# Attention and feed-forward layer on eight cores: new positions of weight work and tail tiles, keys projected in halves, and exponentials over two adjacent PSUM banks in the last ten steps

**Profiler page.** The page is one execution under the profiler, slowest core; times in us unless marked ns, Lnnn a source line. Parts: engine busy times, 40 slices in busy tenths (PEclk is TensorE's granted clock), DMA queues, the critical chain, the costliest instruction groups (busy, mean ns, idle before and its releaser), DMA issues.

```text
span 312.0 us, 7431 instructions; the slowest of 8 cores (306.1 to 312.0 us)
## 1 busy us (share of the span) xinstructions
PE 284.3 (91%) x2349; PEld 164.9 (53%) x2349; DVE 232.3 (74%) x355; ACT 206.3 (66%) x407; POOL 116.9 (37%) x152
## 2 busy tenths in 40 slices
PE   3876999999977999998999999988999999898984
PEld 3732655535454554554555554544555554556974
DVE  1789987887786557898899998887889852581455
ACT  1168796333455447998989989877988868564061
POOL 8234550300000024888585581785268600200000
PEclk9999999999998558999999999999999999999999
DMA  5980356416697700000000002001000000000001
GB/s 129 328 284 34 83 161 169 97 34 145 176 196 139 151 1 3 9 28 4 19 18 21 2 3 67 4 3 41 28 4 0 2 3 2 2 2 2 1 34 36
DMA packets 13413, 19.24 MB, mean 62 GB/s; under 512 B 1920, under 2 KB 6848, under 8 KB 13376
## 3 DMA queue, kind: packets, MB, share of 16 engines
q1 hardware_dynamic: 13088, 18.69, 23.0%
q10 hardware_dynamic: 288, 0.08, 0.2%
HBM read 14.05 MB, written 4.46 MB: 59 GB/s over the span
## 4 chain that ended last, share of the span: by engine, by line
PE 58%; DVE 10%; issue 7%; DMA 6%; ACT 6%; POOL 5%; SPq 5%; DVEq 0%; POOLq 0%; ACTq 0%
PE bank L646 17%; PE bank L627 11%; PE wide L567 7%; PE bank L508 4%; DVE maxes L985 3%; ACT ring L1320 3%; DMA k_parts<-k_split 3%; DVE stats L903 2%; SPq L1685 2%; DMA gate_all<-gate 2%; DMA own<-x_own 2%; PE bank L532 2%; PE bank L519 2%; PE wide L609 1%; PE bank L609 1%
## 5 line engine op out<-in xcount | busy, mean ns | idle before, releaser
L985 DVE TENSOR_REDUCE maxes<-wide 128x2 f32<-128x1024 f32 x128 | 155.2, 1225 | 28.5 <-PE wide L567 27.2
L1320 ACT ACTIVATE ring<-bank 128x512 f32<-128x512 f32 x231 | 125.4, 598 | 32.4 <-PE bank L627 21.0
L567 PE MATMUL wide<-keys,queries 50*128 50x512 f32 x256 | 92.3, 468 | 0.0
L627 PE MATMUL bank<-queries,keys 50*128 50x256 f32 x432 | 84.1, 315 | 4.5 <-DVE maxes L985 2.7
L646 PE MATMUL bank<-ring,values 128*17 128x256 f32 x1008 | 82.2, 399 | 1.9 <-ACT oT L1326 0.7
L627 PEld LDWEIGHTS bank<-queries,keys 50*128 50x128 f32 x432 | 57.0, 195 | 46.9 <-issue 46.6
L567 PEld LDWEIGHTS wide<-keys,queries 50*128 50x128 f32 x256 | 45.0, 191 | 8.7 <-issue 8.7
L1493 POOL TENSOR_TENSOR rstd<-meanvar,half 128x4 f32<-128x4 f32 (+1 forms) x11 | 10.8, 978 | 54.2 <-DVE meanvar L911 54.2
L646 PEld LDWEIGHTS bank<-ring,values 128*17 128x17 f32 x1008 | 17.2, 96 | 20.4 <-issue 7.5
L1590 POOL MEMSET u_turned<- 128x1024 f32 x1 | 1.0, 956 | 51.7 <-PE bank L670 51.7
L1506 POOL TENSOR_TENSOR rden<-oT,inverse 128x8 f32<-128x8 f32 x7 | 11.6, 1661 | 22.1 <-ACT oT L1351 21.5
(11 more groups left out here) (192 smaller groups left out, 366.9 us busy)
## 6 DMA issues: line engine op xcount, KB each, us to landing
x_early<-x SPq DMA_DIRECT2D x4, 512.0 KB, 11.2
x_late<-x SPq DMA_DIRECT2D x4, 512.0 KB, 13.2
k_parts<-k_split SPq DMA_DIRECT2D x8, 256.0 KB, 3.9
keys<-k_parts SPq DMA_DIRECT2D x16, 128.0 KB, 4.1
keys<-k_parts SPq DMA_DIRECT2D x8, 256.0 KB, 5.3
k_parts<-k_split SPq DMA_DIRECT2D x8, 128.0 KB, 5.1
prep<-w_fc SPq DMA_DIRECT2D x8, 128.0 KB, 2.0
prep<-w_proj SPq DMA_DIRECT2D x2, 512.0 KB, 3.5
```

Source lines behind the costliest of these rows:

```text
L567: ins = e.matmul(wide[n % 2][:, half_rows * BANK:(half_rows + 1) * BANK], queries[rows, q // QT, hp, q % QT * P:(q % QT + 1) * P], keys[ro ...
L627: ins = e.matmul(bank[:, i * nq * P:(i + 1) * nq * P], keys[rows, hp, kt * P:(kt + 1) * P], queries[rows, q0 // QT, hp, :])
L985: e.tensor_reduce(maxes[:, BLOCKS[b][0], q, 2 * gp:2 * gp + 2, at], wide[n % 2][:, :].rearrange("p (j n) -> p j n", j=2), AX_X, ALU.max) \
L1320: e.activation(probs[n % RING], banks[USE["s", n][0]], ACT.Exp).then_inc(s_exp, 1)
```

**Starting point.**

| what | value |
|---|---|
| time, median of 3 runs | 315.05 us (313.53 to 335.33) |
| the profiled execution | 313.49 us, span 312.0 us on its slowest core (core 6), 306.1 to 312.0 us over the cores |
| TensorE busy | 284.3 us, 91% of the span |
| VectorE busy | 232.3 us, 74% |
| ScalarE busy | 206.3 us, 66% |
| GpSimd busy | 116.9 us, 37% |
| mean granted TensorE clock by core | 0.965 to 0.989 |
| maxima, VectorE reduce of 128x1024 | 128 of 1225 ns |
| exponential, ScalarE, 128x512 | 256 of about 600 ns |

**Task.**

```python
# x: (1, 4096, 256) f32; 16 heads of 16; keys and values from x convolved with stride 2 (2048 keys)
x = x + attention(layernorm(x))
x = x + ffn(layernorm(x))

def attention(x):
    q = x @ q_w.T + q_b                                   # 4096 queries
    xd = depthwise_conv(x, conv_w, stride=2, pad=1) + conv_b
    k, v = xd @ k_w.T + k_b, xd @ v_w.T + v_b             # 2048 keys
    att = softmax(q @ k.T / sqrt(16))                     # per head
    return (att @ v) @ out_w.T + out_b

def bitlinear(x, w):                                      # w_fc (1024, 256), w_proj (256, 1024)
    scale = clip(mean(abs(w), axis=1), 1e-5)
    tern = clip(round(w / scale), -1, 1)
    return x @ ((w + (tern - w)) * scale).T

def ffn(x):
    h = bitlinear(x, w_fc) + gate * (x @ v.T @ fast_b.T @ u.T)
    return bitlinear(relu(h) ** 2, w_proj)
```

**Modification.**

- From step 54 on, scores are lent pairs of adjacent banks (0 and 1, 4 and 5, 6 and 7) and one exponential covers 1024 columns. Banks 0 and 1 become one tensor.
- In the first chunk's tail the eight hidden tiles are computed one by one, in steps 57 to 62, where four pairs stood in steps 58 to 61; the stages ahead of them come a step earlier, and the copy of the turned attention moves from VectorE to ScalarE.
- `WORK` has new positions. The value bias goes from step 3 to step 45, the low-rank product from 5 to 39, the last piece of `w2` from 55 to 51, and the sizes of the first weight rows from step 7 to step 4. The zeros become a piece of their own at step 18.
- The projections of the last slice of keys are cut into halves by contraction, with units of the search between them; the two units of step 0 in the first group of heads then run without scores between their matmuls.

```diff
@@ -39,6 +39,7 @@
 
     def __init__(self, banks):
         self.banks = list(banks)
+        self.pairs = []
         self.kept = set()
         self.at = {}
         self.before = {}
@@ -56,6 +57,15 @@
         self.newest[bank] = (key, len(self.at))
         if keep:
             self.kept.add(bank)
+
+    def lend_pair(self, first, second):
+        pair = min((p for p in self.pairs if not self.kept & set(p)),
+                   key=lambda p: (max(self.age(i) for i in p), self.pairs.index(p)))
+        banks = self.banks
+        for i, key in zip(pair, (first, second)):
+            self.banks = [i]
+            self.lend(key)
+        self.banks = banks
 
     def age(self, bank):
         return self.newest.get(bank, (None, 0))[1]
@@ -222,9 +232,12 @@
         proj_rows = prep[:, 0:F]
         proj_tmp = [prep[:, F:F + BANK], prep[:, F + BANK:F + 2 * BANK]]
 
-        psum = [ctx.enter_context(nc.psum_tensor(f"bank{i}", [P, BANK], F32)) for i in range(4)]
+        two = ctx.enter_context(nc.psum_tensor("two", [P, 2 * BANK], F32))
+        psum = [ctx.enter_context(nc.psum_tensor(f"bank{i}", [P, BANK], F32)) for i in (2, 3)]
         wide = [ctx.enter_context(nc.psum_tensor(f"wide{i}", [P, 2 * BANK], F32)) for i in range(2)]
-        banks = [p[:, :] for p in psum] + [w[:, j * BANK:(j + 1) * BANK] for w in wide for j in range(2)]
+        banks = [two[:, j * BANK:(j + 1) * BANK] for j in range(2)] + [p[:, :] for p in psum]
+        banks += [w[:, j * BANK:(j + 1) * BANK] for w in wide for j in range(2)]
+        joined = {0: two[:, :], 4: wide[0][:, :], 6: wide[1][:, :]}
         PV_BANK = 2
         pv = banks[PV_BANK][:, 0:CH]
 
@@ -333,28 +346,27 @@
         table.lend(("v", 7))
 
 
-        WORK = ((3, "value_bias", 0), (5, "low", 0), (7, "size", 0), (9, "size", 1), (11, "w1", 0), (12, "size", 2),
-                (13, "w1", 1), (15, "size", 3), (17, "w1", 2), (19, "size", 4), (20, "w1", 3), (21, "size", 5),
-                (23, "w1", 4), (24, "size", 6), (27, "w1", 5), (28, "size", 7), (29, "w1", 6), (31, "w1", 7),
-                (32, "u", 0), (33, "half_size", 0), (35, "half_size", 1), (39, "w2", 0), (41, "w2", 1),
-                (43, "half_size", 2), (44, "ut", 0), (45, "half_size", 3), (47, "ut", 1), (49, "scale", 0),
-                (51, "w2", 2), (55, "w2", 3))
+        WORK = ((4, "size", 0), (5, "size", 1), (7, "w1", 0), (9, "size", 2), (11, "w1", 1), (12, "size", 3),
+                (15, "w1", 2), (17, "size", 4), (18, "zeros", 0), (19, "w1", 3), (20, "size", 5), (21, "size", 6),
+                (23, "w1", 4), (25, "size", 7), (27, "w1", 5), (28, "w1", 6), (29, "w1", 7), (30, "u", 0),
+                (31, "half_size", 0), (33, "half_size", 1), (35, "ut", 0), (36, "ut", 1), (37, "w2", 0),
+                (39, "low", 0), (41, "w2", 1), (43, "half_size", 2), (44, "half_size", 3), (45, "value_bias", 0),
+                (47, "scale", 0), (49, "w2", 2), (51, "w2", 3))
 
         def weight_uses(what, n):
             return {"value_bias": [("vo",)], "low": [("low",)], "w1": [("w1", n)], "ut": [("ut", n)],
                     "w2": [("w2t", n // 2, n % 2)], "scale": [("scale",)]}.get(what, [])
 
-        TAIL_STEPS = (53, 54, 57, 58, 59, 60, 61)
-        TAIL_STAGES = ("turn_attn", "project", "turn_x2", *range(FP))
+        TAIL = {52: ("turn_attn",), 53: ("project",), 56: ("turn_x2",), 57: (0,), 58: (1, 2), 59: (3,), 60: (4, 5),
+                61: (6,), 62: (7,)}
         weights_at = {step: (what, n) for step, what, n in WORK}
-        tail_at = dict(zip(TAIL_STEPS, TAIL_STAGES))
 
         def tail_uses(c, stage):
-            return [("y", c)] * (stage == 0) + [tail_use(c, stage)]
+            return [("y", c)] * (stage == 0) + [tail_use(c, stage)] * (stage not in range(1, FT, 2))
 
         def tail_use(c, stage):
-            return {"turn_attn": ("ta", c), "project": ("o", c), "turn_x2": ("tx", c), "narrow": ("n", c)}.get(
-                stage, ("h", c, stage))
+            named = {"turn_attn": ("ta", c), "project": ("o", c), "turn_x2": ("tx", c)}
+            return named[stage] if stage in named else ("h", c, stage // 2)
 
         def units_of(b, slices):
             group, q0, nq = BLOCKS[b]
@@ -381,8 +393,13 @@
                 table.banks.extend(LATE_BANKS)
                 for i in LATE_BANKS:
                     table.newest[i] = (("search",), 0)
-            for g in range(G):
-                table.lend(("s", step * G + g))
+                table.pairs = [(i, i + 1) for i in joined]
+            for g in range(0, G, 2):
+                if step >= SEARCH_END:
+                    table.lend_pair(("s", step * G + g), ("s", step * G + g + 1))
+                else:
+                    table.lend(("s", step * G + g))
+                    table.lend(("s", step * G + g + 1))
             if j == BLOCK_STEPS[b] - LEAD + 1 and b + 1 < NB:
                 table.lend(("place", b + 1))
             if j == 2 and b > 0:
@@ -509,16 +526,17 @@
                                    stop=(k == KC - 1))
                 ins.then_inc(s_projected, 1)
 
-            def other_keys(s, t):
+            def other_keys(s, t, half=None):
                 first, end, _, _ = TILES[t]
-                i, bank = lend(("rk", s, t))
+                i, bank = lend(("rk", s, t)) if half in (None, 0) else (USE["rk", s, t][0], banks[USE["rk", s, t][0]])
                 if s == 0 and t == 0:
                     e.wait_ge(s_const_k, 16)
-                for k in range(KC):
+                for k in range(KC) if half is None else (half,):
                     convolved(s, k)
                     ins = e.matmul(bank[0:end - first, :], kw[:, k, first:end], xd[:, s, k, :], start=(k == 0),
                                    stop=(k == KC - 1))
-                ins.then_inc(s_filled[i], 1)
+                    if k == KC - 1:
+                        ins.then_inc(s_filled[i], 1)
 
             def values_of(pair):
                 i, bank = lend(("v", pair))
@@ -742,15 +760,16 @@
                                        stop=(n == 2 and k == KC - 1))
                 ins.then_inc(s_filled[i], 1)
 
-            def widen(c, fp):
-
-                if fp == 0:
+            def widen(c, tiles):
+
+                fp = tiles[0] // 2
+                if tiles[0] == 0:
                     times_low(c)
-                i, bank = lend(("h", c, fp))
-                if c == FIRST and fp == 0:
+                i, bank = lend(("h", c, fp)) if tiles[0] % 2 == 0 else (USE["h", c, fp][0], banks[USE["h", c, fp][0]])
+                if c == FIRST and tiles[0] == 0:
                     emptied(("w1", FT - 1))
                     emptied(("ut", 1))
-                for f in (2 * fp, 2 * fp + 1):
+                for f in tiles:
                     at = slice(f * P, (f + 1) * P)
                     o = bank[:, (f % 2) * CH:(f % 2 + 1) * CH]
                     for n, xT in enumerate((xT_hi[c], xT_lo[c])):
@@ -838,18 +858,21 @@
             values_of(6)
             done = max_scores(done, 36)
             place_max(0)
-            other_keys(3, 0)
+            for k in range(KC):
+                other_keys(3, 0, k)
+                done = max_scores(done, done + 2)
             for step, (b, j) in enumerate(STEP):
                 at, end = (2 * goal[step] if step else done), 2 * goal[step + 1]
                 for gp in range(GP):
-                    if at < end:
+                    if at < end and step:
                         score_and_search(step, gp, at)
                         at += 2
                     else:
                         score_pair(step, gp)
                     if step == 0 and gp == 0:
-                        other_keys(3, 1)
-                        at = max_scores(at, at + 2)
+                        for k in range(KC):
+                            other_keys(3, 1, k)
+                            at = max_scores(at, at + 2)
                         values_of(7)
                     if gp == GP - 1:
                         max_scores(at, end)
@@ -1078,11 +1101,7 @@
                     .then_inc(s_hidden, 1)
 
             def tail(stage):
-                if stage == "turn_attn":
-                    i, bank = filled(("ta", FIRST))
-                    e.tensor_scalar(attnT[FIRST][:, :, :], bank.rearrange("p (k n) -> p k n", k=KC), 1.0, None,
-                                    ALU.mult).then_inc(s_emptied[i], 1)
-                elif stage == "project":
+                if stage == "project":
                     project(FIRST)
                     normalise(TAIL_GROUP + FIRST, [x2[:, q, :] for q in range(QT)], [own[:, q, :] for q in range(QT)],
                               s_rows2)
@@ -1093,10 +1112,11 @@
                     e.wait_ge(s_xT, 1)
                     e.tensor_tensor(xT_lo[FIRST][:, :, :], turned, xT_hi[FIRST][:, :, :].bitcast(F32), ALU.subtract) \
                         .then_inc(s_emptied[i], 1)
-                else:
+                elif stage != "turn_attn":
```

(74 more changed lines are left out.)

**Effect.** New time over old: 1.0193, so slower.

The kernel became slower. The changed kernel took 321.81 us (median of 6 runs, 318.48 to 334.04), the kernel before 314.66 us beside it (median of 6). The ratio of the runs is 1.0193, with a 95% interval of 1.0123 to 1.0263.

A forecast was written before the change was run, and what follows sets the result against it. TensorE and VectorE were taken as nearly level until the search ends, then TensorE leading with ScalarE close behind. The sum was 315.05 - 1.5 (start) - 1 (clock) - 2.5 (end), about 310 us, range 303.5 to 315.5.

The forecast's parts named there:

- What bounds the stages: Whole kernel: TensorE and VectorE nearly level until the search ends; after step 54 TensorE leads, ScalarE close behind.
- The start: First steps: halved key projection gains 1.0 us, moved value bias 2.0 us, mostly given back at step 4; net 1.5 us.
- The clock: After the early wait: clock falls to 0.50 for some 20 us on the slowest core; 1 us gain counted.
- The middle: Between start and end: the work only changes places, so nothing gained.
- The exponentials: Last steps: 1024 columns at an estimated 0.95 us, so a step's four save only some 0.2 us.
- The end: Last steps: last queue shrinks with spread-out tiles, 2 us; earlier last piece of w2 and ScalarE copy, 0.5 us.
- The strongest way to slower: ScalarE waits over 5 us at step 4, clock stays low, broken bank pairs delay scores: 318 us; chance of slower 0.06.

**Why the prediction was wrong.**

The forecast was 310 us (303.5 to 315.5), with 0.06 for slower by over 2%. The kernel took 321.81 us against 314.66 us, 1.93% slower by the ratio of the runs. The main cause: the size of the first weight rows moved to step 4 of ScalarE's order, and the rows landed 8.4 us after their issue, at 108.99 us. ScalarE stood 7.0 us, TensorE 5.7 to 7.6 us on every core, and its clock then ran at half for up to 20 us. With nothing changed but the loads of these rows issued 9.5 us earlier (mean of the cores), step 54 began 11.2 us sooner and the kernel took 310.33 us, beside 316.04 us of the kernel before: a ratio of 0.9888 (0.9716 to 1.0059) against 1.0193 (1.0123 to 1.0263).

- **What bounds the stages.** Right in the main: the busy time hardly changed, and most of the loss is waiting and clock.
- **The start: "give back most of the 2.0 us", net gain 1.5 us.** This step failed. The mechanism was named rightly: ScalarE takes its instructions in order, so one that waits for a transfer holds the exponentials and TensorE. The size was wrong: the wait was capped at the 2.0 us that the moved value bias frees. It should have been computed from absolute times. On the slowest core of either kernel the rows are issued at 100.6 us, right behind the keys on SyncE's queue, whether the step is 3 or 4 (96.8 to 103.1 us over the cores of the changed kernel). And three row tiles took a median of 7.7 us from issue to landing in the kernel before (85 to 112 us):

```profile
prep<-w_fc SPq DMA_DIRECT2D x3, 128.0 KB, 7.7
```

That gives 108.3 us. Step 4, freed of its waits, ends on ScalarE at about 102 us in the changed kernel, and TensorE follows within a microsecond. The difference is over 6 us, and the sooner the steps before get done, the longer it is. With the first size alone put early into the kernel before, TensorE waited 1.9 to 3.1 us on four cores, and the ratio was 1.0036 (0.9976 to 1.0095).

- **What the start was worth.** Undersized, and hidden by the wait. With the rows in time, the maxima of block 2 came at 126.0 us against 134.0 us of before: 8.0 us for start and clock together, not 2.5. The halves of the key projection, the late value bias and the late low-rank product make it, and with them a clock that stayed whole up to step 54 on all cores, where all eight of before had stretches below full clock ahead of the maxima of block 2. How it divides between them wasn't tried.
- **The clock: 1 us gained.** Wrong in sign. It was seen that a fall follows the wait, and not that a longer wait on all cores would make it worse. The mean clock over the cores went from 0.976 to 0.967. On the core with the longest span TensorE ran at 0.50 from about 104 to 123 us, busy nearly all the time from 110 us. After the wait itself (7.2 us) this cost 3.9 us more, all of it between the maxima of blocks 1 and 2: with the rows early that stretch took 21.8 us on every core, and in the changed kernel 23.1 us where the clock was at half for some 7 us and 28.2 us where it was for some 20 us. The Trainium skill, "TensorE: Matmul & The Clock Gate", What's actually happening, says that the throttled state is the default and that activity releases it; the trace agrees on the fall in idle time, and shows on this core 13 us of busy work at half clock before the release.
- **The middle: nothing.** Right up to the maxima of block 6: from those of block 2 the kernel before took 90.9 us, the changed one 90.1 us. Wrong behind them. The stretch to step 54 took 25.7 us against 22.9 us, and 25.5 us with the rows early. The output projection (2.0 us of TensorE) and the last piece of `w2` came into it from later steps, and TensorE is busy 24.84 of 25.80 us there. This is 2.8 us that the forecast put at nothing.
- **The exponentials: 0.2 us a step.** The term was oversized. The estimate of 0.95 us for 1024 columns came from a copy and an exponential of different kinds. It measured 1.025 us. Two of them in a row took 2.04 us and four of 512 columns 2.07 us, so a step saves 0.03 us, or 0.11 us where the four come in two pairs of 1.08 us. The Trainium skill, "ScalarE: Activation LUTs", What ACT_TABLE_LOAD costs, gives a fixed part and 0.833 ns for each element of a row; the trace agrees, with (1025 - 598) / 512 = 0.834 ns.
- **The end: 2.5 us gained.** This step failed too. The scores of the last ten steps took 33.1 us against 30.8 us. A hidden tile fills half of one bank and is computed alone; in three of the four banks the second tile comes a step later, and only then does VectorE read them. Scores that need that bank and its neighbour wait for the relu: 2.5 us in two waits. On five cores this made 31.7 us, on three a fall of the clock made 34.6 to 37.0 us; 0.9 us of the 2.3 are the first, 1.4 us the second. The wait of 1.2 us for the placed maxima isn't what costs: without the pairs it was still 1.1 us on every core, and the ten steps took 30.4 us. With the pairs off and the tiles as changed it was 30.4 us on every core, with the pairs on and the tiles at their old steps 30.5 us. So in these steps the two parts cost together what neither costs alone, and the best either gains is 0.4 us, though the projection and the last piece of `w2` had left them: that work was paid ahead of step 54.
- **The strongest way to slower, 318 us.** It named the wait for the rows, the clock and the broken pairs, which are the causes that the runs found, but gave it too small a chance. The rule on which it rests is in the Trainium skill, "PSUM — Partial Sum Buffer", Engine vs sequencer instructions: the queues of ScalarE, VectorE and GpSimdE are strict FIFO. By that rule, the trace agrees: nothing of step 5 ran on ScalarE in its 6.98 us of idle time.

**What to carry to other kernels.**

Before moving an instruction that needs a transfer to an earlier place on an engine that others wait for, compute two absolute times: when the engine gets there, with all the waits that the change removes taken out, and when the data land, from issue on its own queue plus landing under the load of that stretch. Removing waits ahead of it made such a move worse here, not better. Check every combination of parts by the buffers they share: two harmless parts, bank pairs and half-filled banks, made a wait together. Work that leaves a stage is paid where it goes: with about 2.7 us of TensorE work moved ahead into a stretch in which TensorE hardly idles, that stretch got 2.8 us longer, and the steps that it left at best 0.4 us shorter. And price a wait of TensorE with the clock behind it: here 3.4 us cost 7.2 us, and 5.7 to 7.6 us cost 11.1 us.

**What the runs showed of the hardware that was not expected.**

- The clock falls cost more than their wait suggests. Behind a wait of 3.37 us for GpSimd, the granted clock was 0.67 on average over the ten microseconds around it on one core, and on two others it was 0.50 for the whole of the ten behind; the stretch around it took 7.2 us longer than without the wait. Behind the wait of 6.8 us it stayed at 0.50 until about 123 us, although TensorE was busy 5.88 of 6.00 us from 110 to 116 us and all of the next six. How long it lasts differs from core to core: after waits of 5.7 to 7.6 us it was from some 7 us to some 20 us.
- Three transfers of 128 KB, issued while the DMA engines were 0.95 to 0.99 busy with keys and constants, needed 8.4 us to the first use on the slowest core (7.1 to 9.0 us over the cores), though the median over all eight row loads of the page is 3.1 us.
- The fall is not the same on all cores: in one execution the last ten steps ran at whole clock on five cores and partly at half on three, with the same instructions and the same two waits for the relu, 2.5 us together on every core.
